# Moving the mean subtraction of a layer norm from VectorE to TensorE in the first node pass of a two-layer graph network

## The chip, the core and the metric

The kernel is one program on one core of a Trainium2 chip. The metric is the device time of one execution in microseconds (us); lower is better. Each engine of the core (TensorE = PE, VectorE = DVE, ScalarE = ACT, GpSimd = POOL, SyncE = SP) runs its own instructions strictly in the order in which they were issued and waits on semaphores for the others.

## The reference

There are 100,000 nodes with 64 features and 50,000 edges sorted by destination. Two layers follow one another, each with a layer norm and a ReLU ahead of it:

```
h = max(layernorm(x), 0)
x = x + L0_gnn(h)         # two graph convolutions along the edges
h = max(layernorm(x), 0)
x = x + L1_gnn(h)         # relational attention along the edges

def _layernorm(x, axis=-1, eps=1e-05):
    m = mean(x, axis=axis, keepdims=True)
    v = var(x, axis=axis, keepdims=True)
    return (x - m) / sqrt(v + eps)
```

The change concerns the first layer norm alone, and of that the `x - m`, for every node.

## The kernel before

The kernel first prepares the edges (degrees, one-hots), then goes through the nodes twice, then through the edges several times. The first node pass (here: pass T) makes `max(layernorm(x), 0)` for all nodes and writes it, with two numbers per node, to the table `node_rows` (`input_and_place_by_node` in the trace). The second node pass (pass Q) reads the table again and runs the dense products. `over_nodes` issues all of pass T ahead of all of pass Q on every engine.

A block is 2048 nodes: 128 partitions of 16 nodes, thus a tile of 128x1024 float32 (512 KB). There are NB = 49 blocks. Pass T treats block b so:

- SP loads the block into one of three buffers `tx` (`load_x`, issued by `step_t` of SP two blocks ahead, right behind the store of a finished block).
- DVE takes the sum over the 64 features of each node (L543), turns it into a mean (L544) and subtracts it in place (L545). This is `t_centre`.
- ACT squares the centred tile into the one buffer `tsq` (L1401).
- DVE sums the squares (L550) and makes the variance plus eps (L551): `t_variance`.
- ACT takes the square root (L1398).
- DVE copies the two numbers (L556), takes the reciprocal (L558) and multiplies and clamps into `trows` (L559): `t_rows`.
- SP stores `trows` and issues the next load.

On DVE the order of a step is written by hand: variance of block b-1, centring of block b, rows of block b-1. On ACT a step is the root of block b-1 and then the square of block b. TensorE does nothing in pass T.

Beside pass T, POOL gathers rows of x for the edges into a ring of five buffers `own`, 28 groups in all, and SP stores each group (`keep_own`). SP stores the first 12 groups before its first step of pass T; the others are spread over later steps. The gathers are issued without regard to pass T.

Six semaphores of pass T matter: `t_in` (x landed), `centered`, `square`, `var`, `std` and `h` (two increments for each block of finished rows). `Q["turned"]` and `Q["at"]` count blocks of pass Q that TensorE has transposed and that ACT has copied out of PSUM.

Of the kernel before, what the change touches and what calls it, by code (L numbers as in the profile page):

```python
# [6 lines left out]
ALU = mybir.AluOpType  # L7
ACT = mybir.ActivationFunctionType
AX = mybir.AxisListType
# [4 lines left out]
P = 128  # L14
N = 100000
E = 50000
D = 64
# [3 lines left out]
MM = 512  # L21


CB = 16
BROWS = P * CB
NB = -(-N // BROWS)
# [47 lines left out]
def after(eng, sem, value):  # L74

    if value > 0:
        eng.wait_ge(sem, value)
# [20 lines left out]
def build(nc, x, src, dst, eattr, etype, w1, b1, w2, b2, relw, rw1, rw2, out):  # L98
    with ExitStack() as ctx:
# [23 lines left out]
        ident = sb("ident", [P, P])  # L123
        upper = sb("upper", [P, P])
        ones = sb("ones", [P, P])
        spare = sb("spare", [P, 7 * P])
        diag, w1_sb, res_in, fix_two, fix_t, fix_hid = [spare[:, k * P:(k + 1) * P] for k in range(6)]
        first_row = sb("first_row", [P, P])
        carry = sb("carry", [P, P])
        w2_sb = sb("w2_sb", [P, D])  # L130
# [26 lines left out]
        t_stat = sb("t_stat", [P, 2, 5, CB])  # L157
# [39 lines left out]
        tx = part(arena, 0, [3, BW])  # L197
        tsq = part(arena, 3 * BW, [BW])
        trows = part(arena, 4 * BW, [2, CB, TW])
# [19 lines left out]
        qat = part(arena, Q0 + 6 * BW, [2, MM])  # L219
# [77 lines left out]
        def cols(ap):  # L297
            return ap.rearrange("p (c f) -> p c f", f=D)
# [8 lines left out]
        def bank(k, n=1):  # L307
            return banks[:, k:k + n, :].rearrange("p a b -> p (a b)")

        def wide(ap, c, f=D):  # L310
            return ap.unsqueeze(2).to_broadcast([P, c, f])
# [15 lines left out]
        T = sems("t", "steps centered square var std h")  # L327
        t_in, t_out = ring("t_x_loaded", 3), ring("t_rows_stored")
        Q = sems("q", "turned at h relu u g1 added x1 hn hturned ht o os out")
# [21 lines left out]

        at_step = {}
        N_LOADS = 6 + 9
        ROWS_STORED = [16 * ((NB + 1) // 2), 16 * (NB // 2)]
        OUT_STORED = [16 * ((NB + 1) // 2) + 16, 16 * (NB // 2)]
        EDGE_ROWS = 16 * (GE // 2)
# [17 lines left out]
        def nodes_done(eng):  # L374

            all_landed(eng, q_g1, ROWS_STORED)
            all_landed(eng, q_h, ROWS_STORED)
            all_landed(eng, q_out, OUT_STORED)
# [39 lines left out]
        def _(dve):  # L418
            v = nc.vector
            tt, ts, stt = v.tensor_tensor, v.tensor_scalar, v.scalar_tensor_tensor  # L420
# [5 lines left out]
            o = Steps(dve, prep)  # L426
# [97 lines left out]
            o.do(v.reciprocal(mv[:, :, 1], root))  # L524
            dve.wait_ge(loaded, 16 * N_LOADS)
            o.did(v.tensor_copy(relf[:], eti))
            o.did(v.tensor_copy(rel_no[:], iota_i[:, 0:R]))
            o.did(v.tensor_copy(lane_no[:], lane_i[:]))
            o.did(v.tensor_copy(tile_no, iota_i[:, 0:KH]))
            dve.wait_ge(prep_pe, 4)  # L530
            o.did(v.tensor_copy(res_sb[:], bank(2)[:, 0:P]))
            o.did(v.tensor_copy(res1_sb[:], bank(2)[:, P:2 * P]))
# [2 lines left out]


            ot = oq = Steps(dve, T["steps"])

            def t_centre(b):
                st = t_stat[:, b % 2]  # L540
                xin = tx[:, b % 3]
                dve.wait_ge(t_in[b % 3], 16 * (b // 3 + 1) + (16 if b == NB - 1 else 0))
                ot.do(v.tensor_reduce(st[:, 0, :], cols(xin), AX.X, ALU.add))  # L543
                ot.do(ts(st[:, 1, :], st[:, 0, :], 1.0 / D, None, ALU.mult))  # L544
                tt(cols(xin), cols(xin), wide(st[:, 1, :], CB), ALU.subtract).then_inc(T["centered"], 1)  # L545

            def t_variance(b):
                st = t_stat[:, b % 2]
# [4 lines left out]
            def t_rows(b):  # L553
                st = t_stat[:, b % 2]
                after(dve, t_out[b % 2], 16 * (b // 2))
                v.tensor_copy(trows[:, b % 2, :, D:TW], mv[:, b * CB:(b + 1) * CB, :]).then_inc(T["h"], 1)  # L556
                dve.wait_ge(T["std"], b + 1)
                ot.do(v.reciprocal(st[:, 4, :], st[:, 3, :]))  # L558
                stt(out=trows[:, b % 2, :, 0:D], in0=cols(tx[:, b % 3]), scalar=0.0, in1=wide(st[:, 4, :], CB),  # L559
                    op0=ALU.max, op1=ALU.mult).then_inc(T["h"], 1)  # L560

            def step_t(b):
                if b > 0:
                    t_variance(b - 1)
                if b < NB:
                    t_centre(b)
                if b > 0:
                    t_rows(b - 1)

# [382 lines left out]
            o = oe  # L952
# [111 lines left out]
        def _(sp):  # L1064
# [49 lines left out]

            def load_q(b):
                sp.wait_ge(t_out[b % 2], 16 * (b // 2 + 1))
                after(sp, Q["turned"], 2 * (b - 2))
                after(sp, Q["added"], 2 * (b - 2))
                at = b * BROWS
                load(cols(qh0[:, b % 3]), node_rows[at:at + BROWS, 0:D].rearrange("(p c) f -> p c f", c=CB), q_in[b % 3])  # L1120
                for lo, hi in ((0, TAIL_SPLIT), (TAIL_SPLIT, TAIL_P)) if b == NB - 1 else ((0, P),):
                    load(qx[lo:hi, b % 3, :], node_block(x, b, lo, hi), q_in[b % 3])
# [146 lines left out]
        def _(pool):  # L1269
# [36 lines left out]

            all_landed(pool, t_out, ROWS_STORED)
            gather(last_row[:], node_rows, last_i[:, 0:1], placed)
            pool.wait_ge(loaded, 16 * N_LOADS)
            for g in range(GE):  # L1310
# [16 lines left out]
            pool.wait_ge(S["place"], GE)  # L1327
            all_landed(pool, q_g1, ROWS_STORED)
            pool.wait_ge(fix["sent"], 16)
# [9 lines left out]
            scatter(h_t, head_m[:, 0:1], fix_h[:], NPAD + EPAD - 1, fix["sent"])  # L1339
            all_landed(pool, q_h, ROWS_STORED)  # L1340
            pool.wait_ge(fix["sent"], 32)
# [42 lines left out]
        def _(act):  # L1384
            copy, activation = nc.scalar.copy, nc.scalar.activation
# [8 lines left out]
            def step_t(b):  # L1394
                if b > 0:
                    st = t_stat[:, (b - 1) % 2]
                    act.wait_ge(T["var"], b)
                    activation(st[:, 3, :], st[:, 2, :], ACT.Sqrt).then_inc(T["std"], 1)  # L1398
                if b < NB:
                    act.wait_ge(T["centered"], b + 1)  # L1400
                    activation(tsq, tx[:, b % 3], ACT.Square).then_inc(T["square"], 1)  # L1401

            QN = 2 * NB

            def q_turned(n):
                act.wait_ge(Q["turned"], n + 1)
                after(act, Q["h"], n - 1)
                copy(qat[:, n % 2], bank(0)).then_inc(Q["at"], 1)

# [32 lines left out]
            def halves(k):  # L1442
                for n in (2 * k, 2 * k + 1):
                    if n + 1 < QN:
                        q_turned(n + 1)
                    if n < QN:
                        q_hidden(n)
                    if n == 2 * k and 0 <= k - 2 < NB:
                        q_root(k - 2)
                    if 0 <= n - 1 < QN:  # L1450
                        q_g1_rows(n - 1)
                    if 0 <= n - 5 < QN:
                        q_h_turned(n - 5)
# [39 lines left out]
            for g in range(GE):  # L1493
                st = estat[:, g % 2]
# [29 lines left out]
            for g in range(GE):  # L1524
# [3 lines left out]
                st = estat[:, g % 2]  # L1528
# [125 lines left out]
        def _(pe):  # L1654
            matmul, transpose = nc.tensor.matmul, nc.tensor.transpose
# [5 lines left out]
            for t in range(KE):  # L1661
                pe.wait_ge(lo_made, t // GT + 1)
                pe.wait_ge(hi_made, t + 1)
                for k in range(2):
                    ins = matmul(bank(4 + k)[:, 0:KE], lo_hot[t // GT % 2][:, t % GT, :], hi_hot[:, t % 4, k * KE:(k + 1) * KE],
                                 start=t == 0, stop=t == KE - 1, skip_group_check=True)
# [3 lines left out]
            matmul(bank(3)[:, NB:2 * NB], upper[:], rowsum, start=True, stop=True).then_inc(prep_pe, 1)  # L1670
            pe.wait_ge(loaded, 16 * N_LOADS)
            transpose(bank(2)[:, 0:P], res_in, ident[:])
            transpose(bank(2)[:, P:2 * P], fix_two, ident[:]).then_inc(prep_pe, 1)
            pe.wait_ge(prep, at_step["weights"])


            QN = 2 * NB

            def q_turn(n):
                b, half = n // 2, n % 2 * MM  # L1680
                pe.wait_ge(q_in[b % 3], 32 * (b // 3 + 1) + (16 if b == NB - 1 else 0))
                after(pe, Q["at"], n)
                for k in range(4):
                    ins = transpose(bank(0)[:, k * P:(k + 1) * P], qh0[:, b % 3, half + k * P:half + (k + 1) * P], ident[:])  # L1684
                ins.then_inc(Q["turned"], 1)

            def q_hidden(n):
                pe.wait_ge(Q["at"], n + 1)
                after(pe, Q["relu"], n)
                matmul(bank(2), w1_sb[0:D, :], qat[0:D, n % 2], start=True, stop=True)  # L1690
                matmul(bank(3), w1_sb[D:P, :], qat[D:P, n % 2], start=True, stop=True).then_inc(Q["h"], 1)
# [116 lines left out]

            pe.wait_ge(loaded, 16 * (N_LOADS + 2))
            pe.wait_ge(fix["ve"], at_step["fix h"])  # L1810
# [54 lines left out]
            for k, d in enumerate((diag, diag_max[:, 0, :], diag_max[:, 1, :])):  # L1865
                ins = matmul(bank(6)[:, k * P:(k + 1) * P], ones[:], d, start=True, stop=True)
# [20 lines left out]
            for g in range(GE):  # L1887
# [6 lines left out]
                for k in range(GT):  # L1894
                    ins = matmul(bank(7)[:, 0:DW], ident[:], fmask[:, k, :], start=g == 0 and k == 0, stop=False,  # L1895
                                 skip_group_check=True)
# [30 lines left out]
```

## Time and profile before

| | us |
|---|---|
| median of 3 runs | 4298.66 (4294.05 to 4302.61) |
| the profiled execution | 4327.24 |
| its span | 4325.4 |

Over the whole span the profile gives these busy times: DVE 2696.3 us (62%), POOL 2685.7 us (62%), PE 1892.6 us (44%), ACT 1355.7 us (31%). The mean granted TensorE clock is 0.684 of full speed. Pass T lies between 231 and 545 us of the span, and pass Q between 545 and about 1195 us. The shares over the span mix stages with very different limits, so the stage of the change has to be read by itself.

### The profile page before, as it was taken

How to read it: one execution, taken by the hardware profiler on the slowest of the kernel's cores; microseconds unless marked ns; L12 is line 12 of the kernel's file. 1: busy time of each engine (PE TensorE's matmuls, PEld its weight loads, DVE VectorE, ACT ScalarE, POOL GpSimd, SP SyncE). 2: the span in 40 equal slices, each digit the busy share in tenths (PEclk: the TensorE clock that was granted, in tenths of full speed). 3: DMA queues.
4: the chain of work that ended last, by engine and by line, in shares of the span. 5: the costliest groups of instructions: out<-in, count | busy, mean ns of one | idle time of the engine just before them, and what ended most of it. 6: DMA issues, size and time to landing. Idle time of an engine off the chain costs nothing.

```text
span 4325.4 us, 38668 instructions
## 1 busy us (share of the span) xinstructions
PE 1892.6 (44%) x10654; PEld 1519.8 (35%) x10654; DVE 2696.3 (62%) x5055; ACT 1355.7 (31%) x2808; POOL 2685.7 (62%) x2705
## 2 busy tenths in 40 slices
PE   5700088888856530000000002553553668566663
PEld 2200066666634420000000002452442566565553
DVE  9959967887889865666653423564563454444442
ACT  0012255555533321111110001201301201787773
POOL 8877787400068876777757777557666100487787
PEclk9955578898977765555555555686786796666665
DMA  1137787766534325655642224423523402122220
GB/s 53 37 117 243 238 226 223 214 212 196 189 119 130 113 83 151 212 209 186 215 138 64 74 74 126 141 60 109 147 74 108 122 24 63 47 58 58 58 58 29
DMA packets 353879, 540.59 MB, mean 125 GB/s; under 512 B 207936, under 2 KB 220074, under 8 KB 353670
## 3 DMA queue, kind: packets, MB, share of 16 engines
q1 hardware_dynamic: 271910, 438.60, 31.3%
q0 software_dynamic: 81760, 99.52, 9.6%
q8 instruction: 93, 1.52, 0.1%
q14 instruction: 116, 0.95, 0.1%
HBM read 271.64 MB, written 270.30 MB: 125 GB/s over the span
## 4 chain that ended last, share of the span: by engine, by line
POOL 41%; DVE 17%; issue 15%; PE 13%; DMA 8%; ACT 4%; SPq 1%; POOLq 0%; DVEq 0%; ACTq 0%
POOL arena L1286 20%; POOL result L1281 8%; POOL work L1286 7%; POOL slot_rows L1281 5%; DMA work<-slot_rows 4%; DMA arena<-in_x 3%; PE banks L1834 3%; PE banks L1806 3%; PE banks L1698 2%; DVE spare L906 1%; DVE arena L559 1%; DVE arena L545 1%; PE banks L1792 1%; DVE t_stat L543 1%; DVE t_stat L550 1%
## 5 line engine op out<-in xcount | busy, mean ns | idle before, releaser
L1281 POOL DMA_INDIRECT result<-work,outi x392 | 475.3, 1213 | 455.5 <-DVE work L994 334.2
L1286 POOL DMA_INDIRECT arena<-input_and_place_by_node,src_i x252 | 312.0, 1238 | 471.5 <-DVE arena L677 397.0
L1281 POOL DMA_INDIRECT slot_rows<-work,dsafe x392 | 391.2, 998 | 239.5 <-issue 149.7
L1286 POOL DMA_INDIRECT arena<-g_by_node_and_edge,m_idx x392 | 443.5, 1131 | 121.2 <-issue 119.2
L1286 POOL DMA_INDIRECT work<-in_x,dsafe x392 | 431.5, 1101 | 117.2 <-issue 62.2
L1286 POOL DMA_INDIRECT arena<-h_by_node_and_edge,m_idx x392 | 402.5, 1027 | 119.5 <-issue 119.5
L602 DVE SCALAR_TENSOR_TENSOR work<-work 128x1024 f32<-128x1024 f32 (+1 forms) x77 | 116.7, 1515 | 313.3 <-ACT work L1607 240.7
L1792 PE MATMUL banks<-ident,work 128*128 128x128 f32 x520 | 117.1, 368 | 327.1 <-DMA work<-slot_rows 233.2
L1767 PE MATMUL banks<-last_run,carry 128*128 128x64 f32 x4 | 1.1, 362 | 588.1 <-DVE last_run L825 588.1
L1684 PE MATMUL banks<-ident,arena 128*128 128x128 f32 x392 | 69.2, 305 | 393.5 <-DMA arena<-in_x 392.7
L1698 PEld LDWEIGHTS banks<-w_sb,work 128*128 128x128 f32 x1568 | 206.1, 212 | 84.7 <-issue 84.7
L1895 PE MATMUL banks<-work,ident 128*128 128x65 f32 x784 | 169.5, 411 | 118.8 <-ACT work L1630 118.8
L1698 PE MATMUL banks<-w_sb,work 128*128 128x64 f32 x1568 | 220.0, 300 | 0.0
L906 DVE SCALAR_TENSOR_TENSOR spare<-pos,src_i,banks 128x144 f16<-128x144 f16 (+1 forms) x392 | 139.4, 356 | 119.6 <-PE banks L1834 112.6
L1895 PEld LDWEIGHTS banks<-work,ident 128*128 128x128 f32 x784 | 164.2, 322 | 124.1 <-ACT work L1630 124.1
L859 DVE TENSOR_TENSOR work<-work,ends 128x896 f32<-128x896 f32 x28 | 46.8, 1672 | 258.1 <-DMA work<-h_by_node_and_edge 231.6
L1767 PEld LDWEIGHTS banks<-last_run,carry 128*128 128x128 f32 x4 | 0.8, 252 | 588.2 <-DVE last_run L825 588.2
L1286 POOL DMA_INDIRECT work<-input_and_place_by_node,src_i x140 | 172.4, 1232 | 53.5 <-issue 37.1
L1806 PE MATMUL banks<-work 128*128 x1040 | 198.4, 353 | 13.2 <-ACT work L1553 8.1
L1792 PEld LDWEIGHTS banks<-ident,work 128*128 128x128 f32 x520 | 82.8, 189 | 345.3 <-DMA work<-slot_rows 192.2
L1834 PE MATMUL banks<-spare 128*128 128x144 f32 (+1 forms) x784 | 166.4, 343 | 79.5 <-DVE spare L906 77.6
L1684 PEld LDWEIGHTS banks<-ident,arena 128*128 128x128 f32 x392 | 51.7, 159 | 401.7 <-issue 334.3
(329 smaller groups left out, 6454.1 us busy)
## 6 DMA issues: line engine op xcount, KB each, us to landing
slot_rows<-work SPq DMA_DIRECT2D x60, 832.0 KB, 8.7
work<-slot_rows SPq DMA_DIRECT2D x130, 384.0 KB, 3.5
arena<-in_x SPq DMA_DIRECT2D x96, 512.0 KB, 6.0
input_and_place_by_node<-arena SPq DMA_DIRECT2D x49, 528.0 KB, 2.7
arena<-input_and_place_by_node SPq DMA_DIRECT2D x49, 512.0 KB, 6.6
g_by_node_and_edge<-arena SPq DMA_DIRECT2D x49, 512.0 KB, 2.6
h_by_node_and_edge<-arena SPq DMA_DIRECT2D x49, 512.0 KB
arena<-x_of_destination SPq DMA_DIRECT2D x56, 448.0 KB, 4.2
```

The costliest lines, as they stand in the source:

```text
L543: ot.do(v.tensor_reduce(st[:, 0, :], cols(xin), AX.X, ALU.add))
L602: return stt(out=to, in0=of, scalar=0.01, in1=of, op0=ALU.mult, op1=ALU.max)
L859: oc.did(tt(by_column(pd1)[:, 0:GT, :], cols(phd), wide(ends[:, group(g)], GT), ALU.mult))
L906: stt(out=picked[:, 0:n], in0=tile_no[:, 0:n], scalar=tile_of[:, t:t + 1], in1=bank(7)[:, c * KH:c * KH + n], op0=ALU.is_equal, op1=ALU.mu ...
L1281: pool.indirect_dma_start(out=table[:, :], out_offset=bass.IndirectOffsetOnAxis(ap=idx, axis=0), in_=of, in_offset=None, bounds_check=boun ...
L1286: pool.indirect_dma_start(out=to, out_offset=None, in_=table[:, :], in_offset=bass.IndirectOffsetOnAxis(ap=idx, axis=0)).then_inc(signal, 16)
L1684: ins = transpose(bank(0)[:, k * P:(k + 1) * P], qh0[:, b % 3, half + k * P:half + (k + 1) * P], ident[:])
L1698: ins = matmul(bank(4 + n % 2)[:, k * D:(k + 1) * D], qhid[:, n % 2, at:at + P], w2_sb[:], start=True, stop=True)
L1792: ins = transpose(bank(j % 2)[:, k * P:(k + 1) * P], slot_w[:, j % SB, k, D:RW], ident[:])
L1806: ins = matmul(bank(2 + j % 4)[:, at], slot_ht[:, q, at], flat[:, w], start=True, stop=True)
L1834: ins = matmul(bank(7)[:, c * KH:c * KH + n], lane_hot[:, i % 2, c * P:(c + 1) * P], slot_score[k % 2][:, 0:n], start=True, stop=True)
L1895: ins = matmul(bank(7)[:, 0:DW], ident[:], fmask[:, k, :], start=g == 0 and k == 0, stop=False, skip_group_check=True)
```

## The change

`t_centre` leaves DVE. In its place TensorE transposes the block in pieces of 128x128 (two nodes side by side), ACT copies the transposed pieces from PSUM to SBUF, and TensorE multiplies each with `centre`, a 128x128 matrix with two 64x64 blocks of identity minus 1/64. The product is the centred block in its original layout, in PSUM (banks 4 and 5 for even blocks, 6 and 7 for odd ones). ACT squares it from there, and DVE's last operation (L559) reads it from there. DVE's sum, mean and difference are gone; its variance and its rows now stand next to each other in a step.

A block has two halves n = 2b and 2b+1 of 512 columns. TensorE's order is: transposes of half n+1, product of half n. ACT's order in a step is: root of block b-1, copy of half 2b, copy of half 2b+1, square of block b. The counters of pass Q are offset by `T_TURNS`, since pass T now uses them too. The wait of `load_x` is as before.

```diff
+            o.do(v.memset(centre, 0.0))
+            for k in range(2):
+                o.do(v.memset(centre[k * D:(k + 1) * D, k * D:(k + 1) * D], -1.0 / D))
+            o.do(tt(centre, centre, ident[:], ALU.add))
...
-            def t_centre(b):
-                st = t_stat[:, b % 2]
-                xin = tx[:, b % 3]
-                dve.wait_ge(t_in[b % 3], 16 * (b // 3 + 1) + (16 if b == NB - 1 else 0))
-                ot.do(v.tensor_reduce(st[:, 0, :], cols(xin), AX.X, ALU.add))
-                ot.do(ts(st[:, 1, :], st[:, 0, :], 1.0 / D, None, ALU.mult))
-                tt(cols(xin), cols(xin), wide(st[:, 1, :], CB), ALU.subtract).then_inc(T["centered"], 1)
...
-                stt(out=trows[:, b % 2, :, 0:D], in0=cols(tx[:, b % 3]), scalar=0.0, in1=wide(st[:, 4, :], CB),
+                stt(out=trows[:, b % 2, :, 0:D], in0=cols(bank(4 + b % 2 * 2, 2)), scalar=0.0, in1=wide(st[:, 4, :], CB),
...
-                if b < NB:
-                    t_centre(b)
...
-                after(sp, Q["turned"], 2 * (b - 2))
+                after(sp, Q["turned"], T_TURNS + 2 * (b - 2) if b > 2 else 0)
...
                 if b < NB:
+                    for n in (2 * b, 2 * b + 1):
+                        act.wait_ge(Q["turned"], n + 1)
+                        after(act, T["centered"], (n - 2) // 2 + 1)
+                        copy(qat[:, n % 2], bank(n % 2)).then_inc(Q["at"], 1)
                     act.wait_ge(T["centered"], b + 1)
-                    activation(tsq, tx[:, b % 3], ACT.Square).then_inc(T["square"], 1)
+                    activation(tsq, bank(4 + b % 2 * 2, 2), ACT.Square).then_inc(T["square"], 1)
...
+            def t_turn(n):
+                b, half = n // 2, n % 2 * MM
+                pe.wait_ge(t_in[b % 3], 16 * (b // 3 + 1) + (16 if b == NB - 1 else 0))
+                after(pe, Q["at"], n - 1)
+                for k in range(4):
+                    ins = transpose(bank(n % 2)[:, k * P:(k + 1) * P], tx[:, b % 3, half + k * P:half + (k + 1) * P], ident[:])
+                ins.then_inc(Q["turned"], 1)
+
+            def t_centre(n):
+                b = n // 2
+                pe.wait_ge(Q["at"], n + 1)
+                after(pe, T["h"], 2 * (b - 1))
+                for k in range(4):
+                    at = slice(k * P, (k + 1) * P)
+                    ins = matmul(bank(4 + b % 2 * 2 + n % 2)[:, at], qat[:, n % 2, at], centre, start=True, stop=True)
+                if n % 2:
+                    ins.then_inc(T["centered"], 1)
+
             QN = 2 * NB
+            t_turn(0)
+            for n in range(QN):
+                if n + 1 < QN:
+                    t_turn(n + 1)
+                t_centre(n)
```

## Rows read from the trace of the kernel before

**Rows 1.** Windows, TensorE alone: window, length, busy us (instructions), granted clock, DMA share, GB/s.

```profile
300.00:400.00 100.00, 0.00 (x0) 0.50 0.74 235
3620.00:4325.00 705.00, 432.16 (x2163) 0.63 0.17 47
```

**Rows 2.** Waits of ACT in pass T: waiter, releaser, us in total, times, longest.

```profile
ACT arena L1401 <- DVE arena L545: 155.4, 47, 46.1
```

**Rows 3.** Timeline of one block in pass T: start, length, engine, line, operation.

```profile
404.35 1.21 DVE L550 TENSOR_REDUCE t_stat<-arena 128x16 f32<-128x1024 f32 x1
...
404.82 0.43 SPq L1067 DMA_DIRECT2D arena<-in_x  x1
...
405.68 1.21 DVE L543 TENSOR_REDUCE t_stat<-arena 128x16 f32<-128x1024 f32 x1
405.80 0.21 ACT L1398 ACTIVATE t_stat<-t_stat 128x16 f32<-128x16 f32 x1 [1.79 <-DVE t_stat L551]
...
407.13 1.22 DVE L545 TENSOR_TENSOR arena<-arena,t_stat 128x1024 f32<-128x1024 f32 x1
...
408.27 0.18 DVE L556 COPY arena<-work 128x32 f32<-128x32 f32 x1
...
408.64 1.23 DVE L559 SCALAR_TENSOR_TENSOR arena<-arena,t_stat 128x1024 f32<-128x1024 f32 x1
...
409.78 1.21 DVE L550 TENSOR_REDUCE t_stat<-arena 128x16 f32<-128x1024 f32 x1
```

**Rows 4.** Timeline where the steady stream of blocks starts.

```profile
285.98 1.22 DVE L543 TENSOR_REDUCE t_stat<-arena 128x16 f32<-128x1024 f32 x1 [43.60 <-DMA arena<-in_x]
...
288.95 1.23 DVE L559 SCALAR_TENSOR_TENSOR arena<-arena,t_stat 128x1024 f32<-128x1024 f32 x1
```

**Rows 5.** Timeline of the last block of pass T.

```profile
541.64 0.21 ACT L1398 ACTIVATE t_stat<-t_stat 128x16 f32<-128x16 f32 x1 [1.79 <-DVE t_stat L551]
541.89 0.25 DVE L558 RECIPROCAL t_stat<-t_stat 128x16 f32<-128x16 f32 x1 [0.20 <-ACT t_stat L1398]
542.18 1.23 DVE L559 SCALAR_TENSOR_TENSOR arena<-arena,t_stat 128x1024 f32<-128x1024 f32 x1
```

**Rows 6.** ACT's reads of PSUM in pass Q, by line: ns min/median/max, first and last start.

```profile
L1408 ACT COPY arena<-banks x98: 567/586/612, 552.9 to 1159.5; 128x512 f32<-128x512 f32 x98
L1413 ACT ACTIVATE work<-banks,b_sb x98: 1114/1120/1150, 556.8 to 1165.2; 128x1024 f32<-128x1024 f32 x98
```

**Rows 7.** Timeline of TensorE in the last stage (transposes L1875, products L1884).

```profile
4007.93 2.08 PE L1884 MATMUL banks<-res_sb,work 128*128 128x128 f32 x8
4009.80 1.06 PE L1875 MATMUL banks<-ident,work 128*128 128x128 f32 x4
4010.65 1.15 PE L1884 MATMUL banks<-res_sb,work 128*128 128x128 f32 x8
```

**Rows 8.** Timeline of ACT there: the copies that wait for those products.

```profile
4010.04 0.59 ACT L1607 COPY work<-banks 128x512 f32<-128x512 f32 x1 [1.31 <-PE banks L1884]
...
4011.84 0.59 ACT L1607 COPY work<-banks 128x512 f32<-128x512 f32 x1 [0.36 <-PE banks L1884]
```

**Rows 9.** Timeline of TensorE in the score loop (transposes L1792, products L1806).

```profile
3564.04 2.07 PE L1806 MATMUL banks<-work 128*128 x8
3565.91 1.06 PE L1792 MATMUL banks<-ident,work 128*128 128x128 f32 x4
3566.76 1.23 PE L1806 MATMUL banks<-work 128*128 x8
3569.72 0.66 PE L1792 MATMUL banks<-ident,work 128*128 128x128 f32 x4 [1.73 <-DMA work<-slot_rows]
```

**Rows 10.** Windows of the score loop, columns as in rows 1.

```profile
3563.00:3582.00 19.00, 14.26 (x72) 0.73 0.42 123
3582.00:3606.00 24.00, 15.36 (x102) 1.00 0.46 132
```

**Rows 11.** Loads of x in pass T, all 49.

```profile
DMA to landing us min/median/max: 2.6/4.9/6.4
```

More of the change, by code:

```diff
@@ L126, in build @@
         spare = sb("spare", [P, 7 * P])
-        diag, w1_sb, res_in, fix_two, fix_t, fix_hid = [spare[:, k * P:(k + 1) * P] for k in range(6)]
+        diag, w1_sb, res_in, fix_two, fix_t, fix_hid, centre = [spare[:, k * P:(k + 1) * P] for k in range(7)]
         first_row = sb("first_row", [P, P])
@@ L353, in build @@
         N_LOADS = 6 + 9
+        T_TURNS = 2 * NB
         ROWS_STORED = [16 * ((NB + 1) // 2), 16 * (NB // 2)]
@@ L1399, in step_t @@
                 if b < NB:
+                    for n in (2 * b, 2 * b + 1):
+                        act.wait_ge(Q["turned"], n + 1)
+                        after(act, T["centered"], (n - 2) // 2 + 1)
+                        copy(qat[:, n % 2], bank(n % 2)).then_inc(Q["at"], 1)
                     act.wait_ge(T["centered"], b + 1)
-                    activation(tsq, tx[:, b % 3], ACT.Square).then_inc(T["square"], 1)
+                    activation(tsq, bank(4 + b % 2 * 2, 2), ACT.Square).then_inc(T["square"], 1)
             QN = 2 * NB
             def q_turned(n):
-                act.wait_ge(Q["turned"], n + 1)
+                act.wait_ge(Q["turned"], T_TURNS + n + 1)
                 after(act, Q["h"], n - 1)
@@ L1681, in q_turn @@
                 pe.wait_ge(q_in[b % 3], 32 * (b // 3 + 1) + (16 if b == NB - 1 else 0))
-                after(pe, Q["at"], n)
+                after(pe, Q["at"], T_TURNS + n)
                 for k in range(4):
@@ L1687, in q_hidden @@
             def q_hidden(n):
-                pe.wait_ge(Q["at"], n + 1)
+                pe.wait_ge(Q["at"], T_TURNS + n + 1)
                 after(pe, Q["relu"], n)
```

## The prediction

> **What bounds the kernel now.** I read the windows of TensorE first, to see where the change falls: pass T, where TensorE does nothing, its clock stands at 0.50, and the DMA engines are 74% busy [rows 1]. Then the waits of that stretch: ACT's square waits for DVE's difference in 47 of 47 blocks [rows 2], so ACT is not the bound. Then the timeline of one block: DVE's operations follow each other without a gap, and the sum of squares L550 comes again after 409.78 - 404.35 = 5.43 us [rows 3]. DVE sets the period. It manages that because a step interleaves two blocks: while ACT makes the root of block b-1, DVE sums block b, and while ACT squares block b, DVE writes the rows of b-1.
>
> The pass doesn't stream from its beginning. DVE waits 43.60 us for block 2, because SP stores twelve groups of gathered rows ahead of it; the stream starts at 285.98 [rows 4]. The first rows in it (block 1) end at 288.95 + 1.23 = 290.18, the last (block 48) at 542.18 + 1.23 = 543.41 [rows 4, 5]. That is 253.2 us for 47 blocks, 5.39 each. Pass Q's loads stand behind the last store in SP's queue, so what a block gains or loses reaches the end of the kernel 47 times.
>
> **The change part by part.**
>
> *What DVE loses.* From the start of L543 to the start of L556 is 408.27 - 405.68 = 2.59 us [rows 3]. DVE alone would then need 5.43 - 2.59 = 2.84 us for a block.
>
> *What ties the steps together.* The removed work was also what DVE did while ACT was at work. Now follow one block. ACT's root of block b comes ahead of both copies of block b+1 in ACT's queue. The products of b+1 wait for the copies, the square for the second half's product, DVE's sum of squares for the square, the next root for the sum. This ring is closed within one block, with nothing of another block beside it. The period is therefore the sum of its links:
>
> - root, 0.21 [rows 3];
> - the first copy of 512 columns, 0.59 [rows 6], and a hop of 0.04 to the next engine (541.64 + 0.21 to 541.89) [rows 5]; the second copy is done before TensorE asks for it;
> - on TensorE three pieces in order: four products of the first half, the four transposes of the next block's first half, four products of the second half, with the wait until ACT sees the last;
> - the square of 1024 columns from PSUM, 1.12 [rows 6], against 1.06 from SBUF now, and a hop of 0.04;
> - L550's start to the next root's start, 405.80 - 404.35 = 1.45 [rows 3].
>
> Without TensorE this is 0.21 + 0.59 + 0.04 + 1.12 + 0.04 + 1.45 = 3.45 us.
>
> *TensorE's pieces.* The last stage has the same shapes; a product of float32 shows there as two instructions, so four products are x8. At the lower level (1.2 GHz) four products take 4009.80 - 4007.93 = 1.87, four transposes 4010.65 - 4009.80 = 0.85 [rows 7], and four products until ACT's copy 4010.04 - 4007.93 = 2.11 [rows 7, 8]. Together 4.83. At the upper level (2.4 GHz) the last is 4011.84 - 4010.65 = 1.19 [rows 7, 8]; for the others I take half, 0.94 and 0.43, together 2.56. So the period lies between 3.45 + 2.56 = 6.01 and 3.45 + 4.83 = 8.28 us, at either end more than today's 5.39.
>
> *Which level.* The score loop does just this work: four transposes and four products by turns, 72 instructions in 19.0 us [rows 10], so the 24 of one block of pass T in 6.3 us. There the clock swings. After an idle time the first products are slow (2.07), the transposes too (1.06), and the second products fast (1.23) [rows 9]; the mean is 0.73 at an idle time of (19.0 - 14.26) / 3 = 1.6 us for 24 instructions. Where that is shorter for each burst, the same loop stays at 1.00 [rows 10]. In pass T TensorE would idle some 2.5 to 3 us a block (the 3.45 us of the other links, less the transposes that follow its last products), longer than in the score loop; in the last stage, also with longer gaps, the mean is 0.63 [rows 1]. I take the order of the score loop: 1.87 slow, 0.85 slow, then 1.23 + 0.10 until the consumer, together 4.05. Period: 3.45 + 4.05 = 7.50 us.
>
> A rule of the Trainium skill speaks against the change here. TensorE: Matmul & The Clock Gate, Part 4: PE-mode transpose, says that transposes do not count as TensorE work for its clock and leave it at the lower rate. By it, a pass with eight transposes a block would lean to the 8.28 us end, and the sum to the cold rival below; by the score loop's rows, which hold transposes too and reach 1.00, it would not.
>
> *The start of the stream.* In TensorE's queue the transposes of block 2 stand ahead of the second half of block 1, so block 1 now waits for the load that lands at 285.98. From there: 0.85 + 2.11 + 1.12 + 0.04 + 1.45, then 541.89 - 541.64 = 0.25 to the reciprocal, 0.29 to L559, and 1.23 for it [rows 5, 7, 8]: 7.34 us. Block 1's rows end at 293.3 instead of 290.2, 3.1 us later.
>
> *The load.* `load_x` still waits for finished rows, though TensorE is through with the buffer earlier, and the block is wanted earlier: its first transposes stand ahead of the products of the block before. Rows of a block end 0.25 + 0.29 + 1.23 = 1.77 after the root starts [rows 5], the load is issued 0.4 later (404.82, against 408.64 + 1.23 - 5.43 = 404.44 for the rows of the block before) [rows 3], and lands after 4.9 us, at most 6.4 [rows 11]: 7.1 to 8.6 after the root. It is wanted one period plus 0.84 + 1.87 later, 10.2 at a period of 7.50. Hidden; if it weren't, the products of the block before, queued behind these transposes, would be late, and with them ACT's square and all of the ring. At 6.01 it would be wanted at 7.8: hidden at the median, late by up to 0.8 now and then.
>
> *Small edits.* The four operations that make `centre` (at most 128 columns each; even at L550's 1.21 for 1024 columns, 5 us in all) and any delay of blocks 0 and 1 lie under the 43.60 us of rows 4; without that cover they would cost those 5 us. L559 from PSUM: L1413 took 6% more than a square from SBUF, and DVE has idle time of over 3 us a block, so nothing on the ring. The new offsets in pass Q's waits ask for the same events as before. POOL's gathers and SP's stores of them keep their places in SP's order; a slower pass leaves them more room.
>
> *The sum.* 3.1 + 47 x 7.50 - 253.2 = +102 us. It is made on an execution of 4327.24 us (span 4325.4 and 1.8 around it), which is 0.67% above the median; I add it to the median: 4298.66 + 102 = 4401 us.
>
> **The rivals.**
>
> - *Cold*: TensorE never leaves the lower level in its part of the ring. 3.1 + 47 x 8.28 - 253.2 = +139, 4438 us. For it: the longer idle time and the 0.63 of the last stage. Against: the work of a block, 2 x (1.87 + 0.85) = 5.4 us without a gap; in the score loop the level rose after the one slow batch of products and transposes [rows 9]. The rule of the Trainium skill cited above (TensorE: Matmul & The Clock Gate, PE-mode transpose) would give this case too.
> - *Warm*: TensorE stays at the upper level. About 3.1 + 47 x 6.01 - 253.2 = +32, and 4331 us; the load would be late at times, up to some 10 us more. For it: the 1.00 of rows 10. Against: that stretch idles (24.0 - 15.36) / 8.5 = 1.0 us for each burst of 12 instructions [rows 10], this ring about 3 at that level.
> - *Faster*: the blocks overlap after all, and the period falls to what the busiest resource needs, the DMA engines' 0.74 of 5.43 = 4.0 us [rows 1, 3]: 4299 + 47 x (4.0 - 5.39) = 4233. For it: DVE needs only 2.84. Against: ACT's order puts the root of b ahead of the copies of b+1, and there is one `tsq`. It decides where the ring falls under (253.2 - 3.1) / 47 = 5.32, which is 0.69 below the warm sum; two of its links would have to overlap by that much.
>
> **How the numbers follow.** Swinging clock, periods from 6.8 to 8.0, thus 4368 to 4425 us: 0.62. Cold: 0.20. Warm: 0.13. Faster: 0.03; no change, where the links overlap by just enough: 0.02. The predicted time is that of the swinging clock, 4401. The range leaves out half of the warm cases and what lies below, and is cut just above the cold sum: 4345 to 4441. A difference of 0.2%, 9 us, is about what a measurement of this kernel can tell. Slower by more 0.95, within 0.02, faster by more 0.03.
>
> **What the profile after would show.** DVE idles in pass T before L550's successor, waiting for ACT's square, and before the reciprocal, waiting for the root. ACT's square waits for TensorE in every block. The sum of squares recurs after 7 to 8 us instead of 5.43. The granted clock of the stretch is between 0.6 and 0.8, and the first products of a block take about 2 us, the last a little over 1. The DMA share falls to about 0.74 x 5.43 / 7.5 = 0.54. Pass Q and all behind it keep their lengths and start some 100 us later. I am wrong if DVE or the load ends the waits, if the clock stays at one level throughout, or if a later stage takes up part of the shift: if, for example, the longer pass lets POOL's gathers run ahead and pass Q or the first edge pass become shorter by that.

## The result, and the profile after

The changed kernel takes 4383.27 us (median of 4 runs, 4374.36 to 4399.31) against 4299.86 us before; the ratio is 1.019, with a 95% interval of 1.0166 to 1.0214. It is slower by some 83 us, 102 were forecast, and the time lies inside the range of 4345 to 4441.

The windows of pass T for all engines answer to the first line of [rows 1] (window, length, busy us of PE, PEld, DVE, ACT and POOL, granted clock, DMA share, GB/s; PEld is TensorE's loading of weights):

```profile
300.00:400.00 100.00, 61.92 (x343) 57.26 (x343) 41.99 (x71) 30.82 (x56) 76.33 (x93) 0.74 0.59 185
400.00:500.00 100.00, 62.61 (x341) 57.70 (x341) 41.62 (x70) 30.93 (x56) 55.67 (x59) 0.74 0.60 188
```

The window of DVE alone in the kernel before:

```profile
300.00:400.00 100.00, 97.48 (x146) 0.50 0.74 235
```

TensorE now works 62 of 100 us there, and DVE, which set the period before with 97, works only 42. No engine of the pass is busy throughout (POOL's 76 and 56 are its gathers, which run beside the pass), and the DMA share has fallen from 0.74 to 0.59. A stage in which nothing is full points to a chain of waits. The waits of pass T (from 300 to 620 us) name its links (waiter, releaser, us in total, times, longest):

```profile
DVE t_stat L548 <- ACT arena L1401: 172.7, 45, 5.2
ACT arena L1401 <- PE banks L1691: 151.2, 45, 4.7
PEld banks L1691 <- ACT arena L1399: 134.0, 45, 3.2
PE banks L1691 <- ACT arena L1399: 119.0, 45, 2.9
ACT t_stat L1394 <- DVE t_stat L549: 68.4, 45, 1.8
...
PE banks L1682 <- DMA arena<-in_x: 1.2, 2, 0.9
```

Each waits in every one of the 45 blocks: the sum L548 for the square L1401, the square for the products L1691, the products for the copy L1399, the root L1394 for the variance L549. The last row is TensorE's wait for a load: 1.2 us in all. The load is hidden. Before, ACT's square waited too [rows 2], but nobody waited for it.

Two blocks that follow each other, in the timelines of TensorE, ACT and DVE, and the windows of TensorE around the products of the first and of the second:

```profile
313.03 2.07 PE L1691 MATMUL banks<-spare,arena 128*128 128x128 f32 x8 [2.86 <-ACT arena L1399]
314.90 1.06 PE L1682 MATMUL banks<-ident,arena 128*128 128x128 f32 x4
315.75 1.91 PE L1691 MATMUL banks<-spare,arena 128*128 128x128 f32 x8
...
320.96 1.16 PE L1691 MATMUL banks<-spare,arena 128*128 128x128 f32 x8 [2.44 <-ACT arena L1399]
321.96 0.60 PE L1682 MATMUL banks<-ident,arena 128*128 128x128 f32 x4
322.39 1.06 PE L1691 MATMUL banks<-spare,arena 128*128 128x128 f32 x8
```
```profile
317.70 1.02 ACT L1401 ACTIVATE arena<-banks 128x1024 f32<-128x1024 f32 x1 [4.24 <-PE banks L1691]
320.22 0.21 ACT L1394 ACTIVATE t_stat<-t_stat 128x16 f32<-128x16 f32 x1 [1.50 <-DVE t_stat L549]
320.34 1.06 ACT L1399 COPY arena<-banks 128x512 f32<-128x512 f32 x2
323.49 1.02 ACT L1401 ACTIVATE arena<-banks 128x1024 f32<-128x1024 f32 x1 [2.09 <-PE banks L1691]
```
```profile
310.82 1.22 DVE L548 TENSOR_REDUCE t_stat<-arena 128x16 f32<-128x1024 f32 x1 [2.56 <-ACT arena L1401]
...
318.76 1.22 DVE L548 TENSOR_REDUCE t_stat<-arena 128x16 f32<-128x1024 f32 x1 [4.71 <-ACT arena L1401]
...
324.55 1.22 DVE L548 TENSOR_REDUCE t_stat<-arena 128x16 f32<-128x1024 f32 x1 [2.56 <-ACT arena L1401]
```
```profile
313.00:317.70 4.70, 4.67 (x22) 0.50 0.68 224
...
320.90:323.60 2.70, 2.64 (x23) 1.00 0.42 124
```

The sum recurs after 7.94 us and then after 5.79 us, where [rows 3] had 5.43. The first block ran with TensorE at a granted clock of 0.50 (1.2 GHz) from end to end, the second at 1.00 (2.4 GHz). The second can be read off link by link: root to copy 0.12, copy to products 0.62, products to square 323.49 - 320.96 = 2.53, square to sum 1.06, sum to root 1.46 (318.76 to 320.22); together 5.79. In the first, the products took until the square 317.70 - 313.03 = 4.67, and the rest is the same: 7.93. The copies of 320.34 begin only when the root of the block before is made, and that is the point at which the ring closes.

The first rows of the stream and the last (these answer to [rows 4, 5]):

```profile
291.72 1.23 DVE L557 SCALAR_TENSOR_TENSOR arena<-banks,t_stat 128x1024 f32<-128x1024 f32 x1
...
623.84 1.23 DVE L557 SCALAR_TENSOR_TENSOR arena<-banks,t_stat 128x1024 f32<-128x1024 f32 x1
```

47 blocks take 623.84 - 291.72 = 332.1 us, 7.07 each instead of 5.39. Pass T ends at 625.07 instead of 543.41, 81.7 us later; the difference of the medians is 83.4.

### The profile page after: what moved, and what is told of

Its sections match the earlier page's. It is cut to its first block, busy times and chain, and to the rows that moved or that the text cites. A ratio compares the mean times of both kernels' runs of the same rounds, so it can differ in the third digit from the quotient of the medians.

```text
span 4397.6 us, 41263 instructions
## 1 busy us (share of the span) xinstructions
PE 2092.3 (48%) x11830; PEld 1693.3 (39%) x11830; DVE 2586.6 (59%) x4912; ACT 1402.1 (32%) x2906; POOL 2654.2 (60%) x2705
## 4 chain that ended last, share of the span: by engine, by line
POOL 40%; PE 17%; issue 15%; DVE 12%; DMA 9%; ACT 5%; SPq 1%; POOLq 0%; DVEq 0%; ACTq 0%
POOL arena L1282 20%; POOL result L1277 8%; POOL work L1282 7%; POOL slot_rows L1277 5%; DMA work<-slot_rows 4%; DMA arena<-in_x 4%; PE banks L1691 3%; PE banks L1857 3%; PE banks L1829 2%; PE banks L1721 1%; DVE spare L902 1%; DVE t_stat L548 1%; PE banks L1815 1%; PE banks L1848 1%; ACT arena L1401 1%
## 5 line engine op out<-in xcount | busy, mean ns | idle before, releaser
L1282 POOL DMA_INDIRECT work<-in_x,dsafe x392 | 408.7, 1043 | 178.4 <-DMA x_of_destination<-work 64.1
L1691 PE MATMUL banks<-spare,arena 128*128 128x128 f32 x784 | 157.1, 365 | 127.3 <-ACT arena L1399 127.3
L548 DVE TENSOR_REDUCE t_stat<-arena 128x16 f32<-128x1024 f32 x49 | 59.8, 1220 | 232.8 <-ACT arena L1401 232.8
L1691 PEld LDWEIGHTS banks<-spare,arena 128*128 128x128 f32 x784 | 141.3, 270 | 143.4 <-ACT arena L1399 143.4
```

Source lines behind the costliest of these rows:

```text
L548: ot.do(v.tensor_reduce(st[:, 0, :], cols(tsq), AX.X, ALU.add))
L1282: pool.indirect_dma_start(out=to, out_offset=None, in_=table[:, :], in_offset=bass.IndirectOffsetOnAxis(ap=idx, axis=0)).then_inc(signal, 16)
L1691: ins = matmul(bank(4 + b % 2 * 2 + n % 2)[:, at], qat[:, n % 2, at], centre, start=True, stop=True)
```

## The experiments

For each run, the mean block is the distance from the second to the last start of the rows operation, divided by 47. "Before" is the median of the kernel before on the same chip.

| run | mean block, us | clock, 300 to 400 us | time | before | ratio (95%) |
|---|---|---|---|---|---|
| kernel before | 5.39 | 0.50 | 4299.86 | | |
| changed kernel | 7.07 | 0.74 | 4383.27 | 4299.86 | 1.019 (1.0166 to 1.0214) |
| e1 copies first | 6.16 | 0.84 | 4345.55 | 4309.08 | 1.0092 (1.0063 to 1.0122) |
| e2 filler | 5.96 | 1.00 | 4334.93 | 4309.08 | 1.0068 (1.0045 to 1.0092) |
| e3 rows twice | 7.29 | 0.74 | 4397.51 (one run) | | |
| e4 load early | 6.91 | 0.76 | 4391.24 (one run) | | |
| e5 both | 4.33 | 1.00 | 4268.66 | 4299.53 | 0.9934 (0.9908 to 0.9959) |
| e6 before, plain order | 7.84 with one stall | 0.50 | 4372.09 | 4299.53 | 1.0161 (1.0129 to 1.0192) |
| e7 filler, load early | 5.84 | 1.00 | 4332.74 | 4313.39 | 1.0049 (1.0026 to 1.0072) |
| e8 both, stores spread | 4.38 | 0.98 | 4264.80 | 4313.39 | 0.9882 (0.9856 to 0.9908) |
| e9 filler of transposes | 5.81 | 1.00 | 4333.96 (one run) | | |
| e10 filler of products | 5.81 | 1.00 | 4324.71 (one run) | | |

Theory "ring": the steps of one block follow each other in a closed chain, since ACT takes the root of a block ahead of the next block's copies, and no second block runs beside it. Rivals: "clock" (the slow level of TensorE is the cause, the order isn't), "load" (the load of x ends the waits), "VectorE is the bound still".

**e1: ACT's copies ahead of the root.**

```diff
+                if b < NB:
+                    for n in (2 * b, 2 * b + 1):
+                        ... copy(qat[:, n % 2], bank(n % 2)) ...
                 if b > 0:
                     act.wait_ge(T["var"], b)
                     activation(st[:, 3, :], st[:, 2, :], ACT.Sqrt).then_inc(T["std"], 1)
                 if b < NB:
-                    for n in (2 * b, 2 * b + 1):
-                        ... copy(qat[:, n % 2], bank(n % 2)) ...
                     act.wait_ge(T["centered"], b + 1)
```

> ACT issues both copies of block b ahead of the root of block b-1; nothing else is changed. Theory 'ring' (the pass is slow because root, copies, products, square and sum of one block follow each other with no second block beside them): the root and DVE's sum leave the ring, which is then square, copy, products; a block takes 4.3 us at the upper TensorE level and 6.4 at the lower, and since the load is still issued behind finished rows, 5.0 to 5.6 us where the load ends last. Pass T becomes 70 to 95 us shorter than in the changed kernel, about 4290 to 4315 us in all. Rival 'clock' (TensorE's slow level is what costs): the order of ACT's root matters little, TensorE still swings, and the time stays within 25 us of 4383. Rival 'load' (the load of x ends the waits already): no gain at all.

A block takes 6.16 us: 0.9 less than in the changed kernel, but more than the 5.0 to 5.6 that the theory gave. The waits of TensorE (293 to 500 us) show what ends it now:

```profile
PE banks L1683 <- DMA arena<-in_x: 37.8, 24, 3.3
PE banks L1692 <- ACT arena L1395: 34.5, 34, 1.2
```

With the ring shorter, the load that is still issued behind finished rows is late in 24 of some 34 blocks, where it was late in 2 of 45. The shortest blocks are 3.6 to 4.1 us, the longest 8.9. The time, 4345.55, lies above the 4290 to 4315 that "ring" gave, and below the 4358 at which "clock" would begin. The order is in the ring, as "ring" has it; the size was missed, as both the late load and the slow stretches of the clock came on top. The clock rose too, from 0.74 to 0.84, so this run alone doesn't part the order from the clock; e5 and e7 below do.

**e2: a filler that keeps TensorE at work.** Ahead of the products of an even half:

```diff
+                if n % 2 == 0:
+                    for k in range(3):
+                        matmul(bank(2 + k % 2), ident[:], wsrc[:, 0:MM], start=True, stop=True)
                 t_centre(n)
```

> TensorE also makes three products of 512 columns a block that nobody reads, in the time in which it waits for ACT's first copy. Theory 'ring': the filler lies in idle time and keeps TensorE at its upper level, so each block takes what the fastest blocks of the changed kernel take, 5.78 us instead of a mean of 7.07: 47 x 1.29 = 61 us less, 4322 us, and still some 20 us slower than before. Rival 'clock' (without the slow level the change would gain): at or under 4299 us. Rival: the filler doesn't lift the level, and stands in the way of the products: 4383 to 4500 us.

The window of TensorE and its waits on loads:

```profile
300.00:400.00 100.00, 93.67 (x502) 1.00 0.69 221
```
```profile
PE banks L1684 <- DMA arena<-in_x: 2.1, 6, 0.6
```

The clock stands at 1.00 and about half of the blocks (23 of 47) take 5.78 or 5.79 us, exactly the fastest blocks of the changed kernel. More work on TensorE made the pass 52 us shorter (it ends at 573 us). Yet it is still slower than before, so the clock is not all: at the upper level throughout, the ring alone costs 0.4 us a block. The time, 4334.93, is 13 us over the 4322 that "ring" gave (the kernel before took 9 us more on this chip than beside the changed kernel), and far from the 4299 of "clock". The mean is 5.96 and not 5.78; the blocks above that reach 6.6, and some of them hold a late load.

**e7: the filler, and the load early,** to settle that difference. The edit to the load is that of e4:

```diff
             def load_x(b):
-                after(sp, T["h"], 2 * (b - 2))
+                after(sp, Q["turned"], 2 * (b - 2))
...
+                if b + 2 < NB:
+                    load_x(b + 2)
                 if b > 0:
                     sp.wait_ge(T["h"], 2 * b)
                     ... store of block b-1 ...
-                if b + 2 < NB:
-                    load_x(b + 2)
```

> The filler of the run with three unread products a block, and the early load with it; ACT's order is that of the changed kernel. Theory 'ring, and a late load at short periods': with the upper level and a load in time nothing but the ring is left, 5.78 us in nearly every block; pass T ends some 8 us earlier than with the filler alone (5.96 a block), 4322 to 4328 us. Rival 'the filler itself stands in the way of the first products': the blocks stay at 5.96 on average, some 4335 us.

The waits for loads are gone, 32 of 47 blocks take 5.78 to 5.80 us and the mean block is 5.84; pass T ends 8 us earlier than in e2. The difference was the load. The time, 4332.74, says less: it lies above the 4322 to 4328 of the theory, near the 4335 of the rival, and beside a kernel before that took 4313 on this chip.

**e4: the load early, alone.**

> The load of x waits for TensorE's transposes of the buffer instead of finished rows, and is issued ahead of the store; ACT's order is that of the changed kernel. Theory 'ring': the load was hidden, a block stays at 7.07 us but for the swing of the clock, 4383 us within 15. Rival 'load': 20 us or more are won.

A block takes 6.91 us on average against 7.07, with nearly the same numbers of slow and fast blocks: 16 of 7.9 us or more and 12 of 5.78 to 5.80, against 15 and 10. What is gone are the blocks of more than 8 us; there were five, of up to 8.44. In the profiled execution pass T ends at 616 instead of 625 us. That is less than "load" asks for and within what "ring" allows; with one run each, it isn't told apart from no gain.

**e3: DVE's rows twice.**

```diff
+                ot.do(stt(out=trows[:, b % 2, :, 0:D], in0=cols(bank(4 + b % 2 * 2, 2)), scalar=0.0, in1=wide(st[:, 4, :], CB),
+                    op0=ALU.max, op1=ALU.mult))
                 stt(out=trows[:, b % 2, :, 0:D], ...
```

> DVE makes the rows of each block of pass T twice (the same values, 1.22 us more of DVE's time a block), otherwise the changed kernel. Theory 'ring': DVE is not on the ring there, it has over 3 us of idle time a block; pass T keeps its 7.07 us a block, within 0.1 (the load is issued 1.2 us later and still lands in time). Rival 'VectorE is the bound still': 1.22 us more a block, 57 us.

7.29 us a block, 0.22 more than in the changed kernel: over the 0.1 that was allowed, far from 1.22. DVE is not the bound. What makes the 0.22, some 10 us in all, is open: four blocks waited for their load, which was issued 1.2 us later, for 2.8 us in all, which is too little. The fast blocks are fewer (5 instead of 10); with one run it isn't told apart from the swing of the clock, which between the changed kernel and e4 goes with 0.16.

**e6: the kernel before, with DVE's step in the plain order.**

```diff
                 if b > 0:
                     t_variance(b - 1)
-                if b < NB:
-                    t_centre(b)
                 if b > 0:
                     t_rows(b - 1)
+                if b < NB:
+                    t_centre(b)
```

> The kernel before, but with DVE's step in the order variance, rows, then centring, so that no second block stands beside DVE's waits. Theory 'ring': DVE now waits for ACT's square (1.06 and two hops) and root (0.25) in every block, 5.43 + 1.4 = 6.8 us a block, some 64 us more than before: 4364 us, most of what the change cost without any TensorE in it. Rival 'the order of the step matters little, TensorE's work is what costs': within 15 us of 4299.

Its DVE waits between 300 and 600 us:

```profile
DVE t_stat L550 <- ACT arena L1401: 48.2, 43, 1.1
...
DVE t_stat L558 <- ACT t_stat L1398: 8.4, 43, 0.2
```

The steady block is 6.96 us (the mean of 7.84 holds the stall for block 2, which here comes after the first rows), and the kernel takes 1.6% longer, nearly as much as the change cost. No TensorE is in it: only the second block beside DVE's waits is taken away. The forecast was 6.8 and 64 us; measured 6.96 and 73.

**e5: the copies first and the load early.** The edits of e1 and e4 together.

> ACT's copies ahead of the root, and the load early. Theory 'ring': a block takes 4.3 us at the upper level, or what the DMA engines need (0.74 of 5.43 = 4.0 us and some unevenness), so 4.3 to 4.8; pass T is 25 to 50 us shorter than before: 4250 to 4275 us, faster than both kernels. Rival 'clock': TensorE falls to the lower level, 6.4 us a block, 4347 us. Rival 'gathers': SP's stores of the gathered rows, which POOL makes at one group in 17.5 to 18.8 us, hold up SP's queue once a block takes less than 5 us; then 5.0 to 5.3 us a block, 4285 to 4299 us.

The windows of all engines (PE, PEld, DVE, ACT, POOL, clock, DMA share, GB/s), and the rows operation with its first and last start:

```profile
300.00:400.00 100.00, 69.18 (x560) 62.59 (x559) 69.32 (x119) 50.96 (x93) 76.31 (x92) 1.00 0.89 299
```
```profile
L557 DVE SCALAR_TENSOR_TENSOR arena<-banks,t_stat x49: 1224/1225/1226, 240.9 to 494.0; 128x1024 f32<-128x1024 f32 x49
```

Most blocks take 4.0 to 4.15 us, the mean is 4.33, and pass T ends at 495 us, 48 earlier than in the kernel before. Two of its steps in the timeline of ACT and TensorE:

```profile
430.43 1.06 PE L1692 MATMUL banks<-spare,arena 128*128 128x128 f32 x8
431.32 0.60 PE L1683 MATMUL banks<-ident,arena 128*128 128x128 f32 x4
431.52 1.02 ACT L1402 ACTIVATE arena<-banks 128x1024 f32<-128x1024 f32 x1 [1.34 <-PE banks L1692]
...
432.44 1.07 ACT L1395 COPY arena<-banks 128x512 f32<-128x512 f32 x2
...
433.08 1.16 PE L1692 MATMUL banks<-spare,arena 128*128 128x128 f32 x8 [1.15 <-ACT arena L1395]
...
434.04 0.22 ACT L1399 ACTIVATE t_stat<-t_stat 128x16 f32<-128x16 f32 x1 [0.53 <-DVE t_stat L549]
...
435.60 1.02 ACT L1402 ACTIVATE arena<-banks 128x1024 f32<-128x1024 f32 x1 [1.34 <-PE banks L1692]
```

The copies follow the square at once, and the root at 434.04 falls between them and the next square, out of the ring. What is left of the ring is square to copies 0.92, copies to products 0.64, products to the next square 2.52: together the 4.08 us of these blocks. TensorE waits 1.15 us a block and, from the second block of the stream on, stays at 1.00 without any filler. In e7 the clock was 1.00 and the load in time as well, and most blocks took 5.79, no more than the fast blocks of the changed kernel, which have no filler; the 1.71 us between 5.79 and 4.08 are ACT's order. Neither the 6.4 us of "clock" nor the 5.0 to 5.3 of "gathers" came. This version beats both kernels: ratio to before 0.9934. Of the 48 us that pass T is shorter, the medians show 31 (18 to 40 by the interval); where the rest goes is not shown.

**e8: the same, with SP's stores of gathered rows spread wider.** In e5 a slow block (up to 5.6 us) comes about two blocks after nearly every such store; the 6.23 us of the first block of the stream stand behind none.

```diff
-                return [g for g in range(OWN_EARLY, GE) if 10 + 7 * (g - OWN_EARLY) // 2 == turn]
+                return [g for g in range(OWN_EARLY, GE) if 10 + 5 * (g - OWN_EARLY) == turn]
```

> Copies ahead of the root and the load early, and SP's stores of gathered rows from the thirteenth group on spread over five steps each instead of three and a half. Theory 'the slow blocks of that version (4.4 to 6.2 us instead of 4.07, one behind every store of gathered rows) come from those stores': fewer of them fall into pass T, 9 instead of 12, and it ends some 3 to 5 us earlier; pass Q takes the rest, so at most that is won in all. Rival 'the stores held SP's queue because POOL's gathers are late': 10 us or more are won.

Pass T is not shorter: it ends at 497 us, the slow blocks are fewer (8 over 4.4 us) and longer (up to 7.1). Neither theory has it. The ratio of 0.9882 looks better than e5's, but the two were measured beside other runs of the kernel before (4313 and 4300 us), and their own medians are 4 us apart; which of them is better is open.

**e9 and e10: which work lifts the clock.** The edit of e7, with another filler:

```diff
+                    for k in range(12):     # e9
+                        transpose(bank(2 + k // 4 % 2)[:, k % 4 * P:(k % 4 + 1) * P], wsrc[:, k % 4 * P:(k % 4 + 1) * P], ident[:])
+                    for k in range(6):      # e10, in place of it
+                        matmul(bank(2 + k // 4 % 2)[:, k % 4 * P:(k % 4 + 1) * P], wsrc[:, k % 4 * P:(k % 4 + 1) * P], centre, start=True, stop=True)
```

> As the run with the filler and the early load, but the filler is twelve transposes of 128 columns a block instead of three products of 512. Theory 'any dense TensorE work lifts the level': the granted clock of pass T rises from 0.74 to 0.95 or more, a block takes 5.8 to 6.0 us. Rival, the Trainium skill's rule (TensorE: Matmul & The Clock Gate, PE-mode transpose) that transposes don't count as work for the clock: the clock stays at 0.5 to 0.75, and at the lower level twelve transposes take 12 x 0.22 = 2.6 us, just about the idle time, so a block takes 7 to 8.2 us.

> As the run before it, with a filler of six products of 128 columns (the same time on TensorE as twelve transposes, the shape of the pass's own products). Both theories: the clock rises to 0.95 or more, 5.8 to 6.0 us a block. If it doesn't, what lifted the level with 512 columns was their width, and the run with transposes says nothing on transposes alone.

The windows of TensorE, e9 and then e10:

```profile
300.00:400.00 100.00, 72.50 (x617) 1.00 0.70 225
```
```profile
300.00:400.00 100.00, 73.54 (x624) 1.00 0.69 226
```

One block's filler in each, from the timelines of TensorE:

```profile
403.72 1.47 PE L1704 MATMUL banks<-ident,spare 128*128 128x128 f32 x12
```
```profile
399.85 1.50 PE L1704 MATMUL banks<-spare 128*128 128x128 f32 x12
```

Both stand at 1.00 with 5.81 us a block, where e4, the same kernel without a filler, stood at 0.76 with 6.91. Twelve transposes a block, 1.47 us of TensorE's idle time, held the upper level as well as the same time in products.

## Why the prediction was right, step by step

- *DVE set the period, and the interleaving of two blocks let it.* Right. e6 takes only the interleaving away and costs 1.5 us a block.
- *The ring.* Right, link by link; e1 opens it by ACT's order alone, and e5 beside e7 gives the price of that order at one clock, 1.71 us a block. At the upper level it was forecast at 6.01 and is 5.79, at the lower at 8.28 and is 7.94. Three links were sized too large: the root holds back the copy by 0.12 and not 0.21 (ACT starts the next operation before the last has ended), the square from PSUM takes 1.02 and not 1.12 (the nearest row had a bias and a clamp in it, and a square is no slower from PSUM than from SBUF), and the slow products until the square 4.67 and not 4.83.
- *The clock swings.* Right in kind: 0.74 granted where 0.6 to 0.8 was said. The pattern was not the forecast one. I took every block to begin slow and end fast, 7.50 us; in fact some blocks are slow throughout (most of the 15 of 7.9 us or more; two of these wait for a load as well), some fast throughout (10 of 5.78 or 5.79), the others between. The forecast took its pattern from the first of three bursts in the score loop, whose second products took 1.23 us [rows 9]. In the two bursts behind it they took 1.42 and 1.67 us (at 3573.18 and 3579.49 us in the kernel before). With 1.67 in place of 1.23 the same sum gives 7.94. That the pattern's 7.50 came as near as it did is in part luck. The mean of 7.07 against 7.50 is the term of the sum that was mis-sized: 47 x 0.43 = 20 us, all of the difference between +102 and +82. Some 0.25 to 0.3 of it are the three links, the rest the pattern.
- *The cold rival and the rule on transposes.* Refuted here: e9 holds the upper level with transposes for a filler, where e4 without them swings, and the changed kernel's own fast blocks come with eight transposes each, four of them in 0.60 us against 1.06 in the slow blocks. The rule of the Trainium skill (TensorE: Matmul & The Clock Gate, PE-mode transpose), that transposes leave the clock at the lower rate, doesn't agree with these runs of float32 transposes.
- *The warm rival.* Its sum was +32; with TensorE kept busy, e2 and e7 give ratios of 1.0068 and 1.0049, 29 and 21 us. Its late load showed too, in e2 and not in e7.
- *The load hidden.* Right: 2 waits, 1.2 us. It came to bind in many blocks as soon as the ring was opened (e1).
- *The start of the stream, 3.1 us later.* 292.95 against 290.18: 2.8.
- *The faster rival.* It was given 3 in 100 for this change, since ACT's order forbids it. e5 changes that order and the load's, and reaches 4.33 us a block. That is near the 4.0 that the DMA engines were said to need, and their share is 0.89, but what sets the pace of most blocks is still a ring, of 4.08 us.
- *The rest keeps its length.* Nearly: pass Q's last store comes 80 us later, but the profiled executions as wholes are only 72 us apart. Behind pass Q the two differ by some 8 us. All twelve profiled executions run the same code there, from ACT's last clamp in pass Q on, and take 3141 to 3159 us for it; the cause of that spread is open.

## What to carry to other kernels

Before work is taken from the engine that sets the period, look at what it covers: here the removed operations were also the second block beside ACT's root and square, and without them the chain within one block set the pace. After such a move the in-order queue of every other engine has to be read again, since one operation in the wrong place (a root ahead of two copies) closes a ring; moving it, and releasing the load by the operation that really frees the buffer, turned +1.9% into -0.7%. And the ring here, with TensorE in it, had two periods, 5.79 and 7.94 us: with the waits of the ring TensorE's clock swung between its two levels, and at the lower one the ring is longer.

## What the runs showed of the hardware

- More work on TensorE can shorten a stage: three unread products a block raised the granted clock from 0.74 to 1.00 and shortened a block from 7.07 to 5.96 us.
- Float32 transposes hold the clock up as products do (1.00 in e9 and in e10, 0.76 in e4 without either).
- ACT squares 128x1024 float32 from PSUM in 1.02 us, from SBUF, in the kernel before, in 1.06; DVE's rows operation takes 1.22 us from either.
- TensorE works 62 to 63 us of 100 in the changed kernel with a clock of 0.74, and 69 of 100 in e5 with a clock of 1.00: it waits about once a block in both, mostly 2.4 to 2.9 us there and 1.15 us here (1.55 in e9, at 1.00 as well). That the length of the wait is what decides is not shown.
